# Score operands of a head pair in two 64-row tiles, with keys stored once a pair

## The edit

The two heads of a pair get rows 0 to 49 and 64 to 113 of the operands; every score product is addressed to its 64-row tile of the array. Keys are stored once a pair, without zeros. The maxima are turned and copied separately for the two heads' tiles, one by ScalarE and one by VectorE. A mask product that contracted 128 rows becomes two products of 64 rows in the head's own tile, with swapped copies of mask and identity made at the start. Four heads of an ST unit lie in PSUM in the order 0, 2, 1, 3, so that the heads of a pair are in different banks. Some set-up work moves between GpSimd and VectorE, the scheduler's cost model changes, AHEAD is replaced by another table, and so the order of all work is new.

```diff
-STACK = 2 * NEG + 2 * KR
+ODD = P // 2
+STACK = ODD + NEG + KR
-ALL_FILLED_UNTIL = 12.0
-COLD_UNTIL = 8.0
-FIRST_FILL = 4
+ALL_FILLED_UNTIL = 10.0
+COLD_UNTIL = 6.5
+FIRST_FILL = 3
...
-        k_stack = sb("k_stack", [P, 2, H, T], BF16)
-        kc_stack = sb("kc_stack", [P, 2, H, S], BF16)
+        k_stack = sb("k_stack", [P, 2, PAIRS, T], BF16)
+        kc_stack = sb("kc_stack", [P, 2, PAIRS, S], BF16)
...
+        def head_rows(h):
+            return slice(ODD * (h % 2), ODD * (h % 2) + NEG + KR)
+        def place_of(j):
+            return 2 * (j % 2) + j // 2
+        def pe_masked(pe, o, h, weights, moving):
+            half_rows = slice(ODD * (h % 2), ODD * (h % 2) + ODD)
+            for i in range(2):
+                mm = pe.matmul(o, weights[i][half_rows, :], moving[i][half_rows, :], start=False, stop=(i == 1),
+                               tile_position=(ODD * (h % 2), 0))
+            return mm
...                                                    # S
-            q = q_stack[0:STACK, HALVES * a + hf, h // 2, :]
-            k = k_stack[0:STACK, min(a, 1), h, :]
+            rows_of, tile = head_rows(h), (ODD * (h % 2), 0)
+            q = q_stack[rows_of, HALVES * a + hf, h // 2, :]
+            k = k_stack[rows_of, min(a, 1), h // 2, :]
...
                 mm = pe.matmul(ps[:, 0:m], q[:, i * P:(i + 1) * P], k[:, 0:m],
-                               start=True, stop=(a == SELF))
+                               start=True, stop=(a == SELF), tile_position=tile)
                 if a == CAUSAL:
-                    mm = pe.matmul(ps[:, m - P:m], identb[:, :], maskb[:, :], start=False, stop=True)
+                    mm = pe_masked(pe, ps[:, m - P:m], h, (identb, identb_swapped), (maskb, maskb_swapped))
...                                                    # maxima turned
-                    mm = pe.transpose(rows_of[0:2 * NEG, o:o + P],
-                                      nm[:, c, t, 2 * pair:2 * pair + 2, :].rearrange("p j e -> p (j e)"), identb[:, :])
+                    mm = pe.transpose(rows_of[ODD * par:ODD * par + NEG, o:o + P], nm[:, c, t, 2 * pair + par, :],
+                                      identb[:, :], tile_position=(0, ODD * par))
...                                                    # ST
-                mm = pe.matmul(ps[:, j * HT:j * HT + HT - q0], k, q, start=True, stop=not masked)
-                if masked:
-                    mm = pe.matmul(ps[:, j * HT:j * HT + P], maskb[:, :], identb[:, :], start=False, stop=True)
+                mm = pe.matmul(ps[:, place_of(j) * HT:place_of(j) * HT + HT - q0], k, q, start=True, stop=not masked,
+                               tile_position=(ODD * (h % 2), 0))
+                for i in (j - 1, j) if masked and j % 2 else ():
+                    mm = pe_masked(pe, ps[:, place_of(i) * HT:place_of(i) * HT + P], 4 * g + i,
+                                   (maskb, maskb_swapped), (identb, identb_swapped))
...                                                    # keys copied (ScalarE, VectorE)
-                    for par in range(2):
-                        heads = slice(4 * g + par, 4 * g + 4, 2)
-                        o = kc_stack[0:STACK, key[1], heads, :] if key[0] == "kc" else k_stack[0:STACK, key[1], heads, cols(key[2])]
-                        i = act.activation(o, ps[:, 0:2 * n].rearrange("p (i t) -> p i t", i=2), IDN,
-                                           bias=neg_rows[0:STACK, par:par + 1], scale=own_head[0:STACK, par:par + 1])
+                    pairs = slice(2 * g, 2 * g + 2)
+                    o = kc_stack[0:STACK, key[1], pairs, :] if key[0] == "kc" else k_stack[0:STACK, key[1], pairs, cols(key[2])]
+                    i = act.activation(o, ps[:, 0:2 * n].rearrange("p (i t) -> p i t", i=2), IDN,
+                                       bias=neg_rows[0:STACK, 0:1])
...                                                    # maxima copied
-                act.copy(q_stack[0:2 * NEG, HALVES * a + hf, 2 * g:2 * g + 2, :],
-                         ps.bitcast(BF16)[0:2 * NEG, 0:2 * HT].rearrange("p (i t) -> p i t", i=2))\
-                   .then_inc(frees(job), 1)
+                act.copy(q_stack[0:NEG, HALVES * a + hf, 2 * g:2 * g + 2, :],
+                         ps.bitcast(BF16)[0:NEG, 0:2 * HT].rearrange("p (i t) -> p i t", i=2)).then_inc(frees(job), 1)
...
+            elif what == "neg":
+                _, c, par = job
+                a, hf, g = round_of(c)
+                ps = await_bank(dve, job)
+                if part_of(c) == 1:
+                    await_bank(dve, ("ST", c - GROUPS, TPH - 1))
+                dve.tensor_copy(q_stack[ODD:ODD + NEG, HALVES * a + hf, 2 * g:2 * g + 2, :],
+                                ps.bitcast(BF16)[ODD:ODD + NEG, 0:2 * HT].rearrange("p (i t) -> p i t", i=2))\
+                   .then_inc(frees(job), 1)
...                                                    # fillers inside attention
+            if small_tiles(job) and unit in PAIRED:
+                ps = (claim(pe, job) if unit == turn[job][0] else bank(unit)).rearrange("p (a t) -> p a t", t=P)
+                for _ in range(n):
+                    for i, row in enumerate((0, ODD)):
+                        pe.matmul(ps[:, 4 * i:4 * i + 2], identb[row:row + ODD, :],
+                                  identb[row:row + ODD, :].unsqueeze(1).to_broadcast([ODD, 2, P]), start=True, stop=True,
+                                  tile_position=(row, 0))
+                return
```

More of the change, by code:

```diff
@@ L180, with row_tiles @@
 LAST_DENSITY = 0.62
-ALL_FILLED_UNTIL = 12.0
-COLD_UNTIL = 8.0
-FIRST_FILL = 4
+ALL_FILLED_UNTIL = 10.0
+COLD_UNTIL = 6.5
+FIRST_FILL = 3
 def small_tiles(job):
-    return job[0] in ("PV", "nm", "vc") or job[0] == "ST" and job[2] == "B"
+    return job[0] in ("PV", "neg", "vc", "S", "ST")
+def row_tiles(job):
+    return (job[2] % 2,) if job[0] == "S" else (0, 1)
 def array_share(job):
-    return {"sel": 0.94, "nm": 0.25, "turn": 0.45, "out": 0.45, "pt": 0.45, "col": 0.2, "ctxT": 0.4, "own": 0.45, "wqT": 0.45,
+    return {"sel": 0.94, "neg": 0.25, "S": 0.45, "turn": 0.45, "out": 0.45, "pt": 0.45, "col": 0.2, "ctxT": 0.4, "own": 0.45, "wqT": 0.45,
@@ L225 @@
[L225 to L229, removed]
@@ new lines @@
+    ("load", "mask"): -42.25, ("load", "rows"): 63.25, ("load", "w0"): 85.25, ("load", "w1"): -19.5,
+    ("load", "x0"): -101, ("load", "x1"): -1.75, ("mid", "k", 0, 0): -158.25, ("mid", "k", 0, 1): -2.75,
+    ("mid", "k", 1, 0): 537.25, ("mid", "k", 1, 1): -680.25, ("mid", "kc", 0): 196, ("mid", "kc", 1): 250.5,
+    ("mid", "q", 1, 1): -161.5, ("mid", "q", 2, 0): -118.5, ("mid", "q", 2, 1): -20.25, ("mom", 0, 0): 20.75,
+    ("mom", 0, 1): -86, ("mom", 0, 2): -3.25, ("mom", 0, 3): -351.25, ("mom", 1, 0): -4061.25, ("mom", 1, 1): 130.5,
@@ new lines @@
+    ("turn", 11, 0): -641.25, ("turn", 11, 1): -452.75, ("turn", 11, 2): -1078.75, ("turn", 11, 3): -287.25,
+    ("turn", 12, 0): -3774.5, ("turn", 12, 1): -1776, ("turn", 12, 2): -20.75, ("turn", 12, 3): 156,
+    ("turn", 2, 0): -1.25, ("turn", 2, 1): -682, ("turn", 2, 2): 1317.25, ("turn", 2, 3): 15.5,
+    ("turn", 3, 0): -749.25, ("turn", 3, 2): 106.75, ("turn", 3, 3): -381.5, ("turn", 4, 0): -12.25,
+    ("turn", 4, 1): 397.75, ("turn", 4, 3): 626.25, ("turn", 5, 0): -7.25, ("turn", 5, 1): -619.5,
@@ L309, in mm @@
     def mm(n, count=1, fp32=True):
-        return ("PE", count * (0.0025 + n / (592 if fp32 else 2400)))
+        return ("PE", 0.01 + count * (0.0025 + n / (592 if fp32 else 2400)))
     def act(n, count=1, columns=0):
@@ L355, in split @@
             for g in range(GROUPS):
-                copy = [act(2 * HT)] if key[0] == "q" else [("ACT", 2 * (0.245 + 2 * n / 1200))] if key in COPIED_BY_ACT or (*key, g) in COPIED_BY_ACT else [("DVE", 2 * (0.19 + 2 * n / 960))]
-                add(("sel", *key, g), "R", [mm(n, 6, False)] + copy, [("mid", *key), ("sels", "kq"[key[0] == "q"]), ("head_cols",)])
+                copy = [act(2 * HT)] if key[0] == "q" else [("ACT", 0.17 + 2 * n / 1200)] if key in COPIED_BY_ACT or (*key, g) in COPIED_BY_ACT else [("DVE", 0.1 + 2 * n / 960)]
+                add(("sel", *key, g), "R", [mm(n, 6, False)] + copy, [("mid", *key), *(("sels", "kq"[key[0] == "q"], term) for term in range(3)),
+                                                                     ("head_cols",)])
             return None
@@ L363, in split @@
         return ("stk", *key)
-    for name, there in (("rows", 3.0), ("x0", 3.1), ("ctx", 5.0), ("x1", 7.0), ("w0", 6.0), ("w1", 7.4), ("mask", 8.0),
+    for name, there in (("rows", 3.0), ("x0", 3.1), ("ctx", 5.5), ("x1", 6.8), ("w0", 6.0), ("w1", 7.4), ("mask", 8.0),
                         ("bc0", 8.5)):
@@ L369, in plan @@
     add(("later",), None, [("SP", 1.4)], [("mid", "k", CAUSAL, 0), ("mid", "kc", 0)], 16.0)
-    add(("mask",), None, [dve(P)], [("load", "mask")])
-    add(("head_cols",), None, [("POOL", 0.9)], [])
+    add(("mask",), None, [dve_sb(P, 2)], [("load", "mask")])
```

(114 more changed lines are left out.)

180 lines of the change are left out of this document (88 added, 92 removed), and 77 rows, old and new, of the table AHEAD.

## The program it belongs to

```
L0:  x += attention(ln(x); keys = [x (causal), ctx])     # 16 heads of 8
     x += gelu(ln(ln(x)) @ w1) @ w2
L1:  x += attention(ln(x); keys = x) @ Wo1               # SELF
     x += attention(ln(x); keys = ctx) @ Wo2             # CROSS
     x += geglu(ln(x))
L2:  two one-head attentions (x, ctx), two gelu layers, layer norms
L3:  one-head attention over ctx, + x
```

## The kernel as it stood

| | us |
|---|---|
| median of 3 runs | 260.21 (259.68 to 260.91) |
| the profiled execution, its own time | 259.85 |
| its span (slowest core; all cores 256.6 to 258.1) | 258.1 |
| TensorE (PE) busy | 243.1 (94%) |
| VectorE (DVE) busy | 183.2 (71%) |
| ScalarE (ACT) busy | 161.6 (63%) |
| GpSimd (POOL) busy | 66.2 (26%) |
| chain that ended last | PE 76%, DVE 14%, ACT 5%, issue 4% |

### Its profile

One profiled execution on the slowest core, in us unless ns is written; L12 is line 12 of the kernel. 1 busy time (PEld: TensorE's weight loads), 2 busy tenths in 40 slices (PEclk: granted clock), 3 DMA queues, 4 the chain that ended last, 5 costly groups with the idle time before them and its releaser, 6 DMA issues.

```text
span 258.1 us, 6869 instructions; the slowest of 8 cores (256.6 to 258.1 us)
## 1 busy us (share of the span) xinstructions
PE 243.1 (94%) x2367; PEld 160.2 (62%) x2367; DVE 183.2 (71%) x506; ACT 161.6 (63%) x297; POOL 66.2 (26%) x197
## 2 busy tenths in 40 slices
PE   7998999999999897899999999999999999997976
PEld 4795776665657657665665454455466569866754
DVE  7659888889955449898888988947455456637562
ACT  2572685665767846577988767586776846351553
POOL 4148432212311304231332121113303212014230
PEclk9999999999999999999999999999999999999999
DMA  4693055100000000000210000310000000000000
GB/s 136 146 285 128 3 156 129 39 3 3 0 4 3 0 3 0 0 3 1 82 46 0 3 0 3 94 32 3 3 3 0 3 0 3 0 3 1 4 0 20
DMA packets 9767, 8.64 MB, mean 33 GB/s; under 512 B 2189, under 2 KB 9351, under 8 KB 9607
## 3 DMA queue, kind: packets, MB, share of 16 engines
q1 hardware_dynamic: 9111, 7.66, 10.9%
q10 hardware_dynamic: 624, 0.54, 0.6%
HBM read 6.26 MB, written 1.94 MB: 32 GB/s over the span
## 4 chain that ended last, share of the span: by engine, by line
PE 76%; DVE 14%; ACT 5%; issue 4%; POOL 1%; DVEq 0%; POOLq 0%
PE psum L1150 13%; PE psum L1119 11%; PE psum L1047 7%; PE psum L1082 6%; DVE mx L1649 5%; PE psum L1171 3%; PE psum L1146 3%; PE psum L999 3%; PE psum L1074 3%; PE psum L1188 3%; PE psum L1291 3%; PE psum L1098 3%; PE psum L1078 2%; PE psum L1251 2%; PE psum L1014 2%
## 5 line engine op out<-in xcount | busy, mean ns | idle before, releaser
L1649 DVE TENSOR_REDUCE mx<-psum 128x1 f32<-128x512 f32 (+5 forms) x176 | 94.8, 584 | 20.0 <-PE psum L1074 7.1
L1483 ACT ACTIVATE E<-psum 128x1024 f32<-128x1024 f32 (+1 forms) x72 | 68.6, 977 | 21.0 <-PE psum L1119 15.1
L1119 PE MATMUL psum<-q_stack,k_stack 100*128 100x256 bf16 (+1 forms) x224 | 34.5, 265 | 0.8 <-ACT q_stack L1471 0.7
L1150 PE MATMUL psum<-E,v_self 128*9 128x256 f32 (+1 forms) x448 | 32.9, 366 | 0.1
L1951 POOL TENSOR_TENSOR rs<-mv,nhalf 128x1 f32<-128x1 f32 x34 | 18.9, 558 | 40.8 <-DVE mv L1609 40.5
L1082 PE MATMUL psum<-k_stack,q_stack 100*128 100x512 bf16 (+3 forms) x96 | 28.4, 327 | 0.6
L1969 POOL TENSOR_SCALAR nm<-mx 128x8 bf16<-128x8 f32 x28 | 6.8, 244 | 78.0 <-DVE mx L1649 61.5
L1119 PEld LDWEIGHTS psum<-q_stack,k_stack 100*128 100x128 bf16 x224 | 20.9, 97 | 7.5 <-issue 1.7
L1471 ACT COPY q_stack<-psum 4x512 bf16<-4x512 bf16 x28 | 16.0, 571 | 13.0 <-PE psum L1098 12.7
L1251 PE MATMUL psum<-identb 128*128 128x256 bf16 x146 | 22.2, 294 | 0.0
L1251 PEld LDWEIGHTS psum<-identb 128*128 128x128 bf16 x146 | 15.3, 107 | 3.8 <-issue 0.8
(11 more groups left out here) (223 smaller groups left out, 467.0 us busy)
## 6 DMA issues: line engine op xcount, KB each, us to landing
wset<-in_weights SPq DMA_DIRECT2D x1, 1664.0 KB, 15.5
q_stack<-q_scratch SPq DMA_DIRECT2D x6, 192.0 KB, 3.3
bc<-in_bc SPq DMA_DIRECT2D x1, 960.0 KB, 9.3
wset<-in_weights SPq DMA_DIRECT2D x1, 832.0 KB, 6.8
q_scratch<-parts SPq DMA_DIRECT2D x3, 192.0 KB, 2.1
q_scratch<-parts SPq DMA_DIRECT2D x3, 128.0 KB, 1.8
k_stack<-k_scratch SPq DMA_DIRECT2D x2, 192.0 KB, 5.6
x<-in_x SPq DMA_DIRECT2D x2, 128.0 KB, 3.9
```

The source lines that it names most:

```text
L1119: mm = pe.matmul(ps[:, j * HT:j * HT + HT - q0], k, q, start=True, stop=not masked)
L1150: mm = pe.matmul(o, v, e[:, j, 0:HT - q0], start=first, stop=last, tile_position=(0, KB * j), skip_group_check=True)
L1483: r = act.activation(e[:, :, 0:m], ps.rearrange("p (j t) -> p j t", j=4)[:, :, 0:m], ACT.Exp)
L1649: dve.tensor_reduce(o, src, AX.X, ALU.max).then_inc(frees(job), 1)
```

## On the chip

Slower: a run takes 3.4% more time than it did.

| | before | after |
|---|---|---|
| median of 4 runs, us | 260.12 (259.68 to 260.91) | 268.99 (268.15 to 270.03) |
| ratio after / before | | 1.034 (1.0295 to 1.0384) |
| profiled execution, its own time / span, us | 259.85 / 258.1 | 268.15 / 265.3 |
| spans of all cores, us | 256.6 to 258.1 | 262.3 to 265.3 |

What follows compares the result with a forecast made beforehand. TensorE was taken to set the pace in the attention rounds, with VectorE close behind and taking over in places. Gains counted by stretch summed to 12 us, giving 248.5 us, range 239 to 258.

Steps and rivals of the forecast that it cites:

- Two heads of a pair run at once: Second-pass score products on TensorE: four take about 0.22 us in pairs instead of 0.44; 56 units make 12 us.
- The first pass (the scores whose maxima are taken) may give as much again: First-pass score products on TensorE: pairing may give as much again as 12 us, where two units stand side by side.
- Twice as many masked products pair up and cost nothing more: Masked 128-column products on TensorE: they double in number but pair up, so they add no cost.
- VectorE: 5 us less for the keys, 16 us more for the copies, 11 us net: VectorE's load: keys copied once save 5 us, copies of negated maxima add 16 us, net about 11 us more.
- VectorE takes over as the limit: Stretches like 50 to 75 us: 2.3 us on top of 22.14 leaves VectorE nearly full, so little is gained.
- The sum: Whole kernel: 1 us per 25 us in VectorE-limited stretches, 3 in 75-100, 3 in 125-175, 4 behind and at start; 12 gained.
- The strongest way to the other side: Pairs don't overlap; doubled masks and VectorE copies land on full engines: about 266 us; slower by over 0.5% had chance 0.11.

## Review

### Why the prediction was wrong

The main cause: TensorE, the limit, got nothing back. Pairing the heads takes 12.2 us off the score products, but the change puts the same time onto TensorE elsewhere. By the starts of the records, useful TensorE time (without fillers and waits) is 220.5 us before and 221.3 after, and the kernel's loss stands in fillers and waits, 5.1 us more. What was added is paid for the most part, and most of what was saved turns into waits, because VectorE's maxima stand close behind TensorE: with a saving alone VectorE's share of the chain that ended last rose from 14% to 24%. Three runs of the kernel before, each with one thing altered, give the sizes: 105 more changes of tile shape cost 6.6 us (95 more in the changed kernel cost about 4), turning the maxima in 224 products instead of 112 costs 4.5 us, and leaving out half of the second pass's score products (the scores computed again for the exponentials), 13.6 us of TensorE, gains only 2.2 us. The change itself has 91 more changes of shape. 91/105 of 6.6 us is 5.7, and 5.7 + 4.5 − 2.2 = 8.0 us, beside 8.9 us measured with the new order and 10.3 us when every engine takes its jobs in the order of the kernel before.

That the sum comes so near is in part luck, since the 2.2 us contain a fall of the clock. On the fastest core of each profiled execution, all at full clock, the three are 5.4 us (91/105 of 6.2), 4.9 and −5.1 us, together 5.2 us, beside 8.9 us in the changed kernel with the order of the kernel before (265.5 and 256.6 us). The other 3.7 us are not accounted for. The doubled mask products, 4 us more of TensorE, were not tried alone in the kernel before and may hold part of them; that the parts simply add was not tested either.

The steps, one by one:

- *Two heads of a pair run at once, so four score products take 0.22 us instead of 0.44, 12 us in all on the second pass.* Right: these products went from 31.5 to 19.9 us, 11.6 less. But 0.22 holds only behind products of the same tile shape; behind the weighted values, which use another shape, the chain shows 0.33.
- *The first pass (the scores whose maxima are taken) may give as much again, where two units stand side by side.* Wrong. Its products gave 5.4 us, by the starts of the records and without masks. Most of these units go out one at a time, and a single unit in half of the rows has no partner to overlap with: 214 of the 288 products have no other that starts within 15 ns of them.
- *Twice as many masked products pair up and cost nothing more.* Wrong, by 4 us of TensorE (9.2 to 13.2). What that costs the kernel is open: with one of the two left out of the changed kernel, the mask time was back at 9.2 us and the time did not fall, but the clock fell lower in that run, and a saving there may be worth less than the addition cost.
- *VectorE: 5 us less for the keys, 16 us more for the copies, 11 us net.* Too high: a copy takes 422 ns there, not the 571 of ScalarE, so the copies are 11.8 us, and VectorE's busy time rose by 5.5 us (183.2 to 188.7). Moving them doesn't help: with both copies on ScalarE, VectorE had 11.6 us less, ScalarE 15.5 us more, and the kernel was 2.2 us slower.
- *VectorE takes over as the limit, so that most of TensorE's saving is lost.* Right in kind, too mild in size, and wrong in place. It was to leave 12 us of gain; a saving of 13.6 us alone left 2.2 us, 5 us on a core at full clock. It was expected between 50 and 75 us, where TensorE is still busy for 24.80 of 25 us; between 125 and 175 us, where 3 us were to be gained, TensorE's busy time fell from 49.49 to 45.64 us of 50 while VectorE's rose.
- *The sum.* This is the step that failed: it set TensorE's saving against VectorE's cost and had no term for what TensorE itself is given. Two of these terms stood in the diff: every score product now uses 64 rows beside neighbours that use 128 (91 more changes at about 95 ns, some 9 us of TensorE), and the turned maxima are two products where there was one (5.7 us of TensorE). A third, the masks, it had put at nothing.
- *The strongest way to the other side: the pairs don't overlap, 266 us.* The time is near, the way isn't: the pairs overlap, and the kernel is slower all the same.

Two other explanations fall. The new order isn't the loss: with every engine's jobs in the order of the kernel before, the changed kernel took 270.3 us against 269.0 in its own, and the kernel before in the new order took 277.5 (that a third order would suit the changed kernel better isn't excluded). Nor is it the clock alone: in the first of these runs, cores with a granted clock of 1.000 still have spans of 265.8 to 267.4 us (profiled execution) where 256.6 to 258.1 stood before.

What stays open is how much the clock costs the changed kernel in its own order. There the cores of the profiled execution spend 6.8 to 13.7 us at 1.2 GHz, half of the clock. The three cores with 6.8 us have spans of 262.3 to 262.7 us, the one with 13.7 us has 265.3, so about 3 us lie between the best core and the slowest. Extra filler products moved these stretches and didn't remove them. It may be that the new order alone would gain more than 1.3 us and the clock takes part of that back; no run separates the two.

### What to carry to other kernels

Before pairing small products in parts of the array, count what stands next to them: each step between tile shapes is paid like a small product, so a paired product wants neighbours of its own shape, and what is issued singly gains nothing from half a row range. Then count the products that the layout itself adds (masks per tile, turned rows per tile), since on the limiting engine an addition is paid for the most part (4.5 us for 6.0 and 6.6 us for 7.6 of TensorE here). A saving there is worth only the distance to the next engine: look at that engine's share in the very stretches where the saving falls.

### What the runs showed of the hardware

- A change of tile shape costs about 95 ns on TensorE beyond the usual distance from start to start (88 to 112 for the frequent kinds), whether rows or columns change, and also without an explicit tile: products that merely use few columns, such as the turned maxima of the kernel before with four of them, count as another shape (some 150 ns from the last of them to a product of the whole array, 55 between two of them). 64 products of one element, which bring 105 changes, added 7.6 us of TensorE time; the four among them that bring no change added nothing (306 or 307 ns from start to start with them and without).
- Two products in separate 64-row tiles start 3 to 7 ns apart, and the next pair 102 to 116 ns later with 256 elements to move: each alone lasts 264 ns, as in the whole array.
- TensorE's clock fell to 1.2 GHz behind a stretch in which the engine was hardly ever idle. On core 6 of the changed kernel it was busy for 9.87 of 10 us from 10 to 20 us, and was granted 0.52 of its clock from 25 to 32 us. What sets off the fall isn't shown. The windows of that core (length; busy us and number of TensorE's products, its weight loads, VectorE, ScalarE and GpSimd; granted clock; DMA share, GB/s):

```profile
25.00:32.00 7.00, 7.00 (x44) 4.41 (x43) 2.14 (x6) 2.43 (x5) 4.84 (x14) 0.52 0.01 2
10.00:20.00 10.00, 9.87 (x97) 8.08 (x97) 7.65 (x26) 4.98 (x11) 1.86 (x3) 0.94 0.96 255
```

Core 3, which runs the same list of work in the same execution, kept the full clock there:

```profile
20.00:35.00 15.00, 14.85 (x176) 10.69 (x175) 11.65 (x28) 7.33 (x13) 5.59 (x17) 1.00 0.33 109
```
